# Reordering work between VectorE, ScalarE and TensorE at two hand-overs of a two-layer transformer kernel

## The diff under test

Four moves; no arithmetic is added or removed. (1) In the tail of attention 0, three of half 1's odd turned blocks (7, 9 and 11) are copied out by ACT, each behind the even block of its group, instead of by DVE. (2) In attention 1 the load of ScalarE's gelu table moves behind ACT's last turned copy. (3) On TensorE the turn of half 1's residual, `pe_enter(1)`, moves ahead of up group 2, down group 1 ahead of up group 3, and the router's product of item 1 behind up group 4. (4) On DVE the weighings of groups 0, 1 and 2 and the bias steps of groups 1 and 2 move forward, in between half 1's norms, and the copy that keeps x moves behind weighing 2.

```diff
@@ ScalarE, tail of attention 0
                 if TAIL_EVEN[g] == u:
                     a0.act_turned(act, GROUPS // 2 + 2 * g)
+                if g > 0 and TAIL_ODD[g] == u:
+                    a0.act_turned(act, GROUPS // 2 + 2 * g + 1)
@@ ScalarE, attention 1, half 1
             if n == 1:
                 a1.act_o(act, 0)
-            if n == a1.NB[1]:
-                setup.act_table(act, ACT.Gelu)
             if n >= 2:
                 a1.act_turned(act, 1, n - 2)
+        setup.act_table(act, ACT.Gelu)
         e1.act_gelu(act, 0)
@@ VectorE, tail of attention 0
-            if TAIL_ODD[2] == u:
-
-                a0.dve_turned(dve, GROUPS // 2 + 5)
             e0.dve_gate(dve, 0, u)
...
-            for g in (0, 1, 3):
-                if TAIL_ODD[g] == u:
-                    a0.dve_turned(dve, GROUPS // 2 + 2 * g + 1)
+            if TAIL_ODD[0] == u:
+                a0.dve_turned(dve, GROUPS // 2 + 1)
@@ VectorE, experts 1, item 0
         e1.dve_bias(dve, 0)
         a1.dve_x(dve, 1)
+        e1.dve_weigh(dve, 0)
+        e1.dve_bias(dve, 1)
         e1.dve_enter_stats(dve, 1)
         e1.dve_enter_apply(dve, 1)
         e1.enter(dve, 1)
         e1.dve_stats(dve, 1)
-        e1.dve_weigh(dve, 0)
+        e1.dve_weigh(dve, 1)
         e1.dve_apply(dve, 1)
+        e1.dve_bias(dve, 2)
+        e1.dve_first(dve, 1)
+        e1.dve_weigh(dve, 2)
         e1.dve_keep_x(dve, 1)
-        e1.dve_bias(dve, 1)
-        e1.dve_weigh(dve, 1)
-        e1.dve_first(dve, 1)
-        e1.dve_bias(dve, 2)
-        e1.dve_weigh(dve, 2)
         e1.dve_logits(dve, 1)
@@ TensorE, experts 1, item 0
         a1.pe_out(pe, 1)
+        e1.pe_enter(pe, a1, 1)
         e1.pe_up(pe, 2)
-        e1.pe_enter(pe, a1, 1)
+        e1.pe_down(pe, 1)
         e1.pe_up(pe, 3)
-        e1.pe_down(pe, 1)
         e1.pe_down(pe, 2)
         e1.pe_turn(pe, 1)
         e1.pe_down(pe, 3)
-        e1.pe_logits(pe, 1)
         for g in range(E1, NG):
             e1.pe_up(pe, g)
+            if g == E1:
+                e1.pe_logits(pe, 1)
```

## The computation

```python
h = layernorm(x) * (1 + ca) + sa
x = x + ga * attention0(h)      # 16 heads, scores refined by a small MLP, softmax, values, w_o
h = layernorm(x) * (1 + cb) + sb
x = x + gb * experts0(h)        # 8 experts, top 2, silu(x w1) * (x w3) @ w2
h = layernorm(x) * (1 + ca) + sa
x = x + ga * attention1(h)      # 16 heads in 4 groups
h = layernorm(x) * (1 + cb) + sb
y = h
for l in range(4):              # experts1: 4 layers of 4 experts
    probs = softmax(y @ rw[l] + rb[l]); vals, idx = top_k(probs, 2); vals /= vals.sum()
    xe = normalise(y)[None] * g[l] + b[l]
    out = y[None] + gelu(xe @ w1[l] + b1[l]) @ w2[l] + b2[l]
    y = sum_e comb_e * out_e
x = x + gb * y
```

## The kernel as it stood

| | before |
|---|---|
| time, median of 3 runs | 234.88 us (234.87 to 235.14) |
| the profiled execution, its own time | 234.21 us |
| its span, slowest core | 232.3 us (cores 230.9 to 232.3) |
| granted TensorE clock of the cores | 0.985 to 0.998 |
| PE busy | 214.4 us, 92% |
| DVE busy | 157.7 us, 68% |
| ACT busy | 110.0 us, 47% |
| POOL busy | 66.9 us, 29% |

### Its profile

The page is one execution under the profiler, slowest core; times in us unless marked ns, Lnnn a source line. Parts: engine busy times, 40 slices in busy tenths (PEclk is TensorE's granted clock), DMA queues, the critical chain, the costliest instruction groups (busy, mean ns, idle before and its releaser), DMA issues.

```text
span 232.3 us, 5229 instructions; the slowest of 8 cores (230.9 to 232.3 us)
## 1 busy us (share of the span) xinstructions
PE 214.4 (92%) x1857; PEld 186.9 (80%) x1857; DVE 157.7 (68%) x619; ACT 110.0 (47%) x289; POOL 66.9 (29%) x109
## 2 busy tenths in 40 slices
PE   8998988899898996899999999999968999999994
PEld 7977955664695674899989987777868999999994
DVE  2378477467855689837888754486668778777774
ACT  5523223348723483201223644579453555566662
POOL 4678242001520513200310000013315234532540
PEclk9999999999999999999999999999999999999999
DMA  6759999600700059999000005000000000000000
GB/s 175 171 160 203 198 263 360 236 0 4 253 0 1 0 169 291 302 330 358 3 4 0 0 3 181 1 4 0 3 0 0 4 0 0 4 0 4 0 14 11
DMA packets 8361, 21.56 MB, mean 93 GB/s; under 512 B 1712, under 2 KB 6064, under 8 KB 7696
## 3 DMA queue, kind: packets, MB, share of 16 engines
q1 hardware_dynamic: 7616, 20.31, 29.6%
q10 hardware_dynamic: 720, 0.92, 1.4%
HBM read 18.21 MB, written 0.13 MB: 79 GB/s over the span
## 4 chain that ended last, share of the span: by engine, by line
PE 77%; DVE 12%; ACT 5%; issue 3%; POOL 2%; DVEq 0%; ACTq 0%
PE bank L1314 12%; PE bank L1340 12%; PE bank L821 8%; PE bank L592 7%; PE bank L138 4%; PE bank L608 4%; PE bank L853 4%; PE bank L454 3%; PE bank L499 3%; PE bank L727 2%; PE bank L564 2%; PE bank L1005 2%; PE bank L1077 2%; PE bank L741 2%; PE bank L131 1%
## 5 line engine op out<-in xcount | busy, mean ns | idle before, releaser
L1324 ACT ACTIVATE scores<-bank,pars 128x128 f32<-128x128 f32 x128 | 36.3, 370 | 26.0 <-PE bank L1314 26.0
L1340 PE MATMUL bank<-e_w,scores 128*128 128x128 f32 x256 | 33.9, 276 | 2.6 <-DVE scores L1368 2.2
L1314 PE MATMUL bank<-scores,e_w 128*128 128x128 f32 x256 | 34.3, 278 | 0.0
L1340 PEld LDWEIGHTS bank<-e_w,scores 128*128 128x128 f32 x256 | 31.1, 192 | 3.1 <-issue 2.6
L1314 PEld LDWEIGHTS bank<-scores,e_w 128*128 128x128 f32 x256 | 31.1, 192 | 0.2 <-issue 0.2
L821 PE MATMUL bank<-qk,e_w 128*128 128x128 f32 (+1 forms) x192 | 26.0, 278 | 0.0
L821 PEld LDWEIGHTS bank<-qk,e_w 128*128 128x128 f32 (+1 forms) x192 | 22.9, 182 | 0.7 <-issue 0.3
L592 PE MATMUL bank<-e_w,mlp_w 128*128 128x256 f32 (+4 forms) x88 | 20.7, 357 | 2.9 <-DVE e_w L579 1.5
L830 ACT ACTIVATE rope_parts<-bank 128x256 f32<-128x256 f32 (+1 forms) x24 | 9.1, 380 | 28.9 <-PE bank L821 24.2
L574 ACT ACTIVATE e_w<-bank 64x256 f32<-64x256 f32 (+4 forms) x22 | 7.4, 337 | 28.2 <-PE bank L564 28.2
L592 PEld LDWEIGHTS bank<-e_w,mlp_w 128*128 128x128 f32 x88 | 14.1, 189 | 8.0 <-ACT e_w L574 5.4
(11 more groups left out here) (183 smaller groups left out, 429.3 us busy)
## 6 DMA issues: line engine op xcount, KB each, us to landing
e_w<-in_e_w SPq DMA_DIRECT2D x4, 2048.0 KB, 20.3
e_w<-in_e_w SPq DMA_DIRECT2D x4, 960.0 KB, 11.9
e_w<-kerple_shifted SPq DMA_DIRECT2D x2, 1024.0 KB, 12.9
e_w<-in_w_qk SPq DMA_DIRECT2D x4, 256.0 KB, 5.9
e_w<-in_b_rows SPq DMA_DIRECT2D x1, 1024.0 KB, 4.9
a_w<-in_a_w SPq DMA_DIRECT2D x1, 849.0 KB, 6.1
e_w<-kerple_shifted SPq DMA_DIRECT2D x2, 256.0 KB, 4.7
w_v_o<-in_w_v SPq DMA_DIRECT2D x1, 512.0 KB, 15.6
```

Source lines behind the costliest of these rows:

```text
L1314: mm = pe.matmul(self.h_ps[g % self.UPS][:, P * fc:P * fc + P], self.w[:, i // HALVES, e, P * fc:P * fc + P], self.xe[:, g % self.XS, :], ...
L1324: op = act.activation(self.hid[:, g % self.HS, fc, :], self.h_ps[g % self.UPS][:, P * fc:P * fc + P], ACT.Gelu, bias=self.par(i // HALVES, ...
L1340: mm = pe.matmul(self.y_ps[g % 2][:, 0:P], self.hid[:, g % self.HS, fc, :], self.w[:, i // HALVES, e, F1 + P * fc:F1 + P * fc + P], start= ...
```

## Measured

Faster: a run takes 0.83% less time than it did.

| | before | after |
|---|---|---|
| time, median of 7 interleaved runs | 235.33 us (lowest 234.87) | 233.37 us (lowest 232.06) |
| ratio of the fast runs | | 0.9917, 95% interval 0.9893 to 0.9941 |
| profiled execution, its own time and span | 234.21 us, 232.3 us | 233.91 us, 232.1 us |
| DVE busy, ACT busy | 157.7 us, 110.0 us | 156.0 us, 111.8 us |

A forecast was written before the change was run, and what follows sets the result against it. TensorE, busy 92% of the span, was taken as the bound, so only its idle stretches could give time. Tail 0.55 plus item 0's 0.4 made 0.95 us, giving 233.95 us, 8 times in 10 within 233.3 to 234.8.

The forecast's parts named there:

- The tail: End of attention 0: taking the 0.60 us copy off VectorE's chain starts the last turns and heads about 0.55 us earlier.
- the two later ones: Tail of attention 0: the two later copies leave VectorE too, but lie beside GpSimd's 1.40 us and add nothing.
- Item 0 at full clock: Item 0 of experts 1: TensorE's waits of 1.82 and 0.40 us go, but only 0.4 us comes back.
- idle pieces of about 1 and 0.5 us: Item 0 of experts 1: TensorE idles about 1 us before item 1's turn, about 0.5 us more before the residual's.
- GpSimd's scaling behind the router: Experts 1: up group 6 needs this scaling; the first of two ends near 179.15 us, the group began at 179.72.
- the router: Experts 1, ahead of up group 6: its exponentials start with the same logits as before.
- only stretches where TensorE stands idle can give time back: Whole kernel: TensorE is busy 92% of the span, so only its idle stretches can give time; the change acts in two.
- The rival of the forecast: Experts 1's router delayed 0.8 us, a tanh and gate behind the heads as much: 235.5 us; slower given 0.07.
- The table load: Attention 1: the load moves in a stretch where TensorE is packed, so it gives nothing.

## Looking back

### Why the prediction was right in direction, with half the saving

**The cause of the gain.** The kernel became faster by a ratio of 0.9917 (0.9893 to 0.9941), 1.95 us. The main part, 1.21 us, is two savings on every core. The tail of attention 0, from one sum of the softmax to the first head product, went from 8.79 to 8.19 us, because a copy of 0.60 us left VectorE's part of the chain. Item 0 of experts 1, from the first up group to the router's product of item 2, went from 20.23 to 19.61 us on a core at full clock, because TensorE no longer waits 1.83 and 0.40 us for weighings. The likely rest is TensorE's clock: before, the wait for a weighing let the granted clock fall from 1.00 to 0.50 on five of the eight profiled cores, whose item 0 took 21.8 to 22.7 us, and after the change none fell. With item 0's two orders alone the kernel took 1.4 us less (ratio 0.9940, 0.9916 to 0.9964), of which waits explain 0.61. With the wait merely filled by seven products of zeros, nothing else changed, all eight cores kept their clock and took 20.23 to 20.25 us. In 20 timed runs of the kernel before, the slowest core had a mean clock of 0.984 or 0.985 in ten, and such a core was in none of the seven runs after. That the falls went away is shown; how much of the time they were is not (see what stays open).

**The range held by luck.** The measured 233.37 us lies just inside the range of 233.3 to 234.8 us, which was counted from a kernel before of 234.88 us. Beside the kernel after it measured 235.33. The ratio of 0.9917 taken of 234.88 would be 232.9 us, below the range.

**The tail: right, 0.55 us forecast, 0.60 measured.** The forecast took one copy of 0.60 us off the chain on VectorE and gave the two later ones, beside GpSimd's scaling, nothing; the stretch shrank by just the one copy. ScalarE's first tanh behind the last copies did come 0.5 us later against the head products, the second did not, and no stretch behind grew.

**Item 0 at full clock: right mechanism, 0.4 us forecast, 0.61 measured.** The forecast let the two waits of 1.83 and 0.40 us go and put idle pieces of about 1 and 0.5 us in their place; they were 0.81 and 0.44. It named GpSimd's scaling behind the router as what then holds up group 6, and TensorE does wait there, for 0.33 us. The mis-sized part was the router: it was taken to begin no earlier than before, and its first step on VectorE began 0.20 us earlier, because a bias step and a weighing no longer stood between the norm and it in VectorE's list. Up group 6 began 0.72 us earlier, the next router's product about 0.61.

**The clock: the step that was missing.** The forecast began from the claim that only stretches where TensorE stands idle can give time back, and its sum counted a wait as worth its length. That step failed: on five of eight cores TensorE was busy but at half clock behind the wait, and the change gave that time back too. The forecast was read from core 6 alone, on which the clock never fell in this stretch. The table of the cores held a hint: 0.985 for core 4 and 0.998 for core 6 at equal spans of 232.3 us. The mean alone does not place a fall, though: core 1's 0.993 came from one 7.8 us into the kernel. On core 4 a down group behind the wait took 2.05 us against about 1.1. A fall cost 1.6 us on four cores and 2.4 on one. The Trainium skill, TensorE: Matmul & The Clock Gate, section What's actually happening, says that the gate passes half or all of the pulses by how busy the array has lately been. The trace agrees: behind the wait of 1.83 us, whole stretches at a granted clock of 0.50 or 1.00, and values between (0.58, 0.71) only where it changed.

**The rival of the forecast did not come.** It had 235.5 us, with the router delayed by 0.8 us by a weighing and a bias ahead of it and by its product's place behind up group 4. The router was 0.20 us earlier. The product's place did cost something: with VectorE's order alone, and the product ahead of up group 4, the router began a further 0.4 us earlier.

**The table load: right, nothing.** With the gelu table loaded behind the last turned copy, the last copy on ScalarE came about 1.5 us earlier against the first up group, but the first gelu began 1.09 us behind that group in both kernels. The move was not timed by itself.

**The parts do not add up one by one.** The tail's copies alone save 0.60 us on every core and made the kernel slower, 1.0044 (1.0023 to 1.0065). The wait in item 0 was still there and came 0.60 us earlier, and now a core that was late fell too: it spent 22.70 us in item 0 and ended at 234.1 us, where the late core before, not fallen, ended at 232.3. In five of the eight timed runs the slowest core, at 233.5 to 234.5 us, had a mean clock of 0.984 or 0.985. Together with item 0's orders, which remove the falls, the ratio went from 0.9940 to 0.9917; the 0.54 us between them fit the copies' 0.60, but the two intervals overlap. That the loss of the copies alone is the clock's rests on the profiles: with the copies and a filled wait no core fell and no stretch had grown. The time of that kernel, 0.9981 (0.9903 to 1.0059), is too uncertain to show it by itself.

**What stays open.** The two savings leave 0.74 us of the 1.95, with an interval of 0.2 to 1.3. How much of this is the falls, and how much the luck of which core is late, isn't separated. The runs that bear on it do not agree in size. Item 0's two orders gave 0.8 us (0.2 to 1.4) beyond their waits. Fifteen products of zeros in the wait also removed every fall and cost a core at full clock 0.75 us, and the kernel was 0.6 us slower: the falls gave back about 0.15 us (-0.3 to 0.6). Seven such products cost nothing and gave 0.9995 (0.9939 to 1.0052). And VectorE's order alone, with three of eight cores still falling, was as fast, 0.9942, as both orders. A fall counts in the time only when it makes the slowest core. Nor was it tried why a wait that comes at another moment brings other cores down.

### What to carry to other kernels

Read the granted clock of every core behind each long wait of TensorE (here 1.57 and 1.83 us), not only on the core that the page shows, before a wait is priced at its length. Where the time is that of the slowest core, a saving ahead of such a wait can meet a fall on a core that is already late and lose more than it saves, as the copies alone did; so remove the wait first. Filling it kept the clock up but gave no gain in time that was clear of noise. A filling must be shorter than the wait; here 7 products fitted into 1.83 us and 15 cost 0.75 us.

### What the runs showed of the hardware that was not expected

A wait of 1.83 us on TensorE, and even one of 1.57 us, brought the clock to half on some cores (five and three of eight) and not on others that executed the same instructions with the same waits; where 0.44 and 0.81 us stood in its place, with 3.9 us of products between, the clock fell on none of the sixteen cores profiled. The cores of one execution reach the same instruction at very different times, each counted from its own first instruction: the sum over group 6 of the softmax in attention 0 began between 86.6 and 89.0 us before, and between 86.8 and 90.1 us after. That spread of 2.5 to 3.3 us is larger than the whole gain, and together with the falls it picks the slowest core. A product of zeros (128 by 128, float32) that is written once appears as two passes of 0.11 us each.
